# Attention on one Trainium2 core: the causal mask added to the diagonal score blocks by VectorE instead of by identity matmuls

## The chip, the cores and the metric

The kernel runs on one core of a Trainium2 chip. The metric is device time in microseconds (us), the median of several runs. The core has TensorE (PE, matmuls into PSUM), VectorE (DVE), ScalarE (ACT), GpSimd (POOL) and SyncE (SP), which issues the DMAs. Each works through its own program in order, and they meet at semaphores.

## The reference

Two pre-layernorm blocks on x of 4 x 512 x 512: a gated linear recurrence, a feed-forward layer of 2048, causal attention, and a layer with eight low-rank experts of which two are chosen per row. The part that is changed is the attention:

```
scores = einsum('bqhd,bkhd->bhqk', xq, xk) * scale          # 16 query heads, 4 key heads, 128 wide
causal_add = triu(full((S, S), -2.3819763e+38), k=1)        # S = 512
probs  = softmax(scores + causal_add)
x      = x + einsum('bhqk,bkhd->bqhd', probs, xv).reshape(B, S, 2048) @ Wo
```

The query block of 128 rows number qb needs the keys of blocks 0 to qb. Of these only the last, the diagonal block, has masked entries.

## The kernel before, in words

The stages follow one another: recurrence, feed-forward, attention, experts. Each f32 operand is held as two f16 parts, hi and lo, so every product is three matmuls (`mm3`, lines 343 to 345).

Attention has 16 steps (`att_step(it)`), one for each pair of key head and batch. A step has four query heads, h = 0 to 3, and the order of the work on every engine is written out by hand. "Head 1 of step 4" below is it = 4, h = 1. Steps 0, 1, 14 and 15 are written out, the others run in loops. In steps 1, 14 and 15 the layernorm of another batch is worked in between the heads.

On PE a step runs in this order: scores of head 0; the query projection of head 2; the weighting of the values for head 2 of the step before (`weigh_v`); the value projection (`values`); scores of head 1; query projection of head 3; `weigh_v` for head 3 of the step before; the key projection of the next step; scores of head 2; `weigh_v` for head 0; the next step's first query; two quarters of the output projection of the step before (`att_back(it - 1, 0)` and `(it - 1, 1)`); scores of head 3; the third quarter; `weigh_v` for head 1; the next step's second query; the last quarter.

Scores of a head go to three PSUM banks (`S_TILES`): query block 3 to bank 2, blocks 2 and 0 to bank 3, block 1 to bank 4. After the three matmuls of a query block a fourth, on line 481, adds the mask to its diagonal 128x128 columns, as identity times mask. The banks are used by every head; `scores` of the next head waits until the exponentials of the last have read them (`s_exp`).

From there a head goes through all engines. DVE takes the row maxima (line 1102) and makes the negated, scaled maximum `sneg` (line 1104). ACT makes the exponentials (line 786) and their high half (line 795). POOL makes the low half (line 1347). The SP queue turns both halves with two DMA transposes into pT (line 289), which `weigh_v` needs a good head later. DVE normalises the output of `weigh_v` (line 1116), ACT and POOL split it (lines 801 and 1353), and SP turns it into aoT (line 297), behind the pT transposes of a later head: in `flip_ao(it - 1, 3)` behind those of head 1. `att_back(it - 1, 0)` waits for it.

Between the heads the engines share other work. DVE multiplies each new query or key by the rotary tables (`rotate`, lines 1092 to 1094), POOL adds the halves (line 1327), ACT makes the high half (line 775), POOL the low half (line 1333). For the values ACT makes the high half as soon as PE has them (line 817) and DVE the low half (line 1139); on DVE this stands just ahead of the maxima of head 1.

The mask is a bf16 tile `causal` of 128 x 128 in SBUF. Semaphore `s_ready` counts score banks, three for each head, `s_max` maxima, four for each head.

Of the kernel before, what the change touches and what calls it, by code (L numbers as in the profile page):

```python
# [31 lines left out]
P = 128  # L32
# [37 lines left out]
ALU = mybir.AluOpType  # L70
# [10 lines left out]
def cols(t, start, n):  # L81

    return t[:, start:start + n] if isinstance(start, int) else t[:, bass.ds(start, n)]


def need(eng, sem, count):

    if not (isinstance(count, int) and count <= 0):
        eng.wait_ge(sem, count)
# [22 lines left out]
def k_at(it):  # L112

    return (it % 2) * L


def build(nc, x_in, w_in, gnw_in, bias_in, gate_b_in, rope_in, tri_in, ident_in, mask_in, out):
    ctx = ExitStack()
    with ctx:
        def sb(name, n, dt=f32, parts=P):  # L120
            return ctx.enter_context(nc.sbuf_tensor(name, [parts, n], dt))

        def sem(name):
            return ctx.enter_context(nc.semaphore(name))
# [14 lines left out]
        ident, causal = sb("ident", P, f16), sb("causal", P, bf16)  # L139
# [45 lines left out]
        q_h, q_l = w_h[:, Q_HOME:V_HOME], w_l[:, Q_HOME:V_HOME]  # L185
        v_h, v_l = w_h[:, V_HOME:SLOT1], w_l[:, V_HOME:SLOT1]
        k_h, k_l = w_h[:, K_HOME:W_COLS], w_l[:, K_HOME:W_COLS]


        bank = [ctx.enter_context(nc.psum_tensor(f"bank{i}", [P, L], f32)) for i in range(8)]  # L190
# [25 lines left out]

        rp_ready, rp_read, rp_sum, rp_hi, rp_lo = (sem(n) for n in ("rp_ready", "rp_read", "rp_sum", "rp_hi", "rp_lo"))
        v_ready, v_hi, v_lo = sem("v_ready"), sem("v_hi"), sem("v_lo")
        s_ready, s_max, s_neg, s_exp, s_inv = (sem(n) for n in ("s_ready", "s_max", "s_neg", "s_exp", "s_inv"))
        p_hi, p_lo = sem("p_hi"), sem("p_lo")  # L220
        pT_in = [sem("pT_in0"), sem("pT_in1")]
        y_flipped = sem("y_flipped")
# [15 lines left out]
        S_TILES = ((2, ((3, 0),)), (3, ((2, 0), (0, 3 * P))), (4, ((1, 0),)))  # L238
# [101 lines left out]
        def _(pe):  # L340
            def mm3(dst, ah, al, bh, bl, first, last):

                nc.tensor.matmul(dst, ah, bh, start=first, stop=False)  # L343
                nc.tensor.matmul(dst, ah, bl, start=False, stop=False)  # L344
                return nc.tensor.matmul(dst, al, bh, start=False, stop=last)  # L345
# [125 lines left out]
            def scores(it, h):  # L471
                G = GH * it + h
                pe.wait_ge(rp_lo, 5 * it + h + 2)
                for i, (bk, parts) in enumerate(S_TILES):
                    need(pe, s_exp, 4 * G - (3, 1, 0)[i])
                    for qb, at in parts:
                        n = (qb + 1) * P
                        qs = slice(h * L + qb * P, h * L + (qb + 1) * P)
                        mm3(bank[bk][:, at:at + n], q_h[:, qs], q_l[:, qs], cols(k_h, k_at(it), n), cols(k_l, k_at(it), n), True, False)

                        i_ = nc.tensor.matmul(bank[bk][:, at + qb * P:at + n], ident[:, :], causal[:, :], start=False, stop=True)  # L481
                    i_.then_inc(s_ready, 1)

            def weigh_v(it, h):
# [42 lines left out]
            def att_step(it, prev=True, following=True):  # L527


                T = 5 * it + 3  # L530
                scores(it, 0)
                pe.wait_ge(rp_read, T - 1)
                query(it, 2, 0)
                if prev:
                    weigh_v(it - 1, 2)
                pe.wait_ge(rp_read, T)
                values(it)
                scores(it, 1)
                pe.wait_ge(rp_read, T + 1)
                query(it, 3, 0)  # L540
                if prev:
                    weigh_v(it - 1, 3)
                if following:
                    yT_there(N_ATT + (it + 1) % B if isinstance(it, int) and it < 2 else N_ATT + B - 2)
                    pe.wait_ge(w_lo, FIRST_ATT_CHUNK + 4 * ((it + 1) // B) + 4)
                    pe.wait_ge(v_lo, it + 1)
                    key(it + 1, 1)
                scores(it, 2)
                pe.wait_ge(v_lo, it + 1)
                weigh_v(it, 0)  # L550
# [355 lines left out]
        def _(dve):  # L906
# [189 lines left out]
            def maxima(G, h):  # L1096

                o = (h % 2) * NT
                for i, (bk, parts) in enumerate(S_TILES):
                    dve.wait_ge(s_ready, 3 * G + i + 1)  # L1100
                    for qb, at in parts:
                        nc.vector.reduce_max(smax[:, o + qb:o + qb + 1], bank[bk][:, at:at + (qb + 1) * P], AX.X).then_inc(s_max, 1)  # L1102
                dve.wait_ge(s_max, 4 * G + 4)
                nc.vector.tensor_scalar(sneg[:, o:o + NT], smax[:, o:o + NT], -SCORE, LOG_S_P, ALU.mult, ALU.add).then_inc(s_neg, 1)  # L1104

# [20 lines left out]
            def att_step(it, ln=None, ln_b=None, norm=None, prev=True, following=True):  # L1126
# [3 lines left out]
                X = X_ATT + NT * (it - 1)  # L1130
                last_b = (b + 3) % B
                maxima(G, 0)
                need(dve, rp_lo, T)
                rotate(T, 0, 0)
# [6 lines left out]
                if ln is not None:  # L1141
                    ln_lo_part(ln, ln_b, (0, 1))
                maxima(G + 1, 1)
                rotate(T + 1, 1, 0)
                recip(G + 1, 1)
# [4 lines left out]
                if ln is not None:  # L1150
                    ln_lo_part(ln, ln_b, (2, 3))
                maxima(G + 2, 2)
                ao_part(it, 0)
                if following:
# [335 lines left out]
```

## Time and profile before

| | us |
|---|---|
| median of three runs (1521.95 to 1522.64) | 1522.22 |
| profiled execution | 1526.8 |
| its span, first to last instruction | 1525.0 |
| attention, first to last mask matmul | 735.0 to 1393.5 |
| PE busy in the span | 1447.0 |
| DVE busy in the span | 871.1 |

The profile is of one execution. Times are from the start of its span. A matmul is pipelined: the duration in a row is longer than the distance from its start to the next start, and its end is modelled. PEld is PE's loading of weights, which overlaps the matmul before. What stands in brackets behind a row of the timeline is how long the engine had been idle before it and what ended that. `issue` there is a wait that the profile has no releaser for.

### The profile page before, as it was taken

To read this page: it belongs to the slowest core of one execution; us is meant where nothing else is said; L and a number is where in the kernel's file an instruction comes from. 1 tells how busy PE (TensorE), PEld (TensorE's weight loads), DVE (VectorE), ACT (ScalarE), POOL (GpSimd) and SP (SyncE) were. 2 spreads that over 40 slices of the span, in tenths; PEclk is the share of its full clock that TensorE was granted. 3 is DMA by queue.
4 is the path that set the end of the run, shared out by engine and by line. 5 is a ranking of instruction groups with operands and counts; after the bars stand their busy time and mean duration, and the time that the engine had idled before them with its cause. 6 is when DMAs were issued, how large, how long until landed. Compare 5 with 4: busy or idle time off the path is not lost.

```text
span 1525.0 us, 28523 instructions
## 1 busy us (share of the span) xinstructions
PE 1447.0 (95%) x9472; PEld 776.5 (51%) x9472; DVE 871.1 (57%) x1525; ACT 571.4 (37%) x1172; POOL 523.8 (34%) x422
## 2 busy tenths in 40 slices
PE   6899999999999999999879999999999999988778
PEld 3444444444444444444546566665666666655334
DVE  5778763333323333555767566666666666776763
ACT  4454442212221121232445544554554455444210
POOL 1232220000000000000666667667666666664420
PEclk9999999999999999999999999999999999999889
DMA  6100001000100000000266555455555555555002
GB/s 237 42 1 21 21 21 42 21 21 21 41 21 21 21 29 26 18 17 18 60 124 115 101 112 95 99 107 114 100 103 113 108 101 107 110 103 108 16 29 83
DMA packets 260093, 101.64 MB, mean 67 GB/s; under 512 B 250192, under 2 KB 250192, under 8 KB 260048
## 3 DMA queue, kind: packets, MB, share of 16 engines
q1 hardware_dynamic: 260048, 101.06, 30.0%
q8 instruction: 26, 0.43, 0.1%
q14 instruction: 19, 0.16, 0.0%
HBM read 34.97 MB, written 4.19 MB: 26 GB/s over the span
## 4 chain that ended last, share of the span: by engine, by line
PE 77%; issue 7%; POOL 6%; DVE 5%; ACT 3%; DMA 1%; SPq 0%; POOLq 0%; DVEq 0%; ACTq 0%
PE bank L343 26%; PE bank L345 25%; PE bank L344 25%; POOL p_hl L1347 2%; POOL r_cos L1327 2%; PE bank L374 1%; POOL ao_hl L1353 1%; DVE y_l L945 1%; ACT y_h L685 1%; POOL w_l L1333 1%; PE bank L481 1%; ACT p_e L786 1%; ACT w_h L775 1%; DVE stats L919 0%; DMA stage<-w_in 0%
## 5 line engine op out<-in xcount | busy, mean ns | idle before, releaser
L343 PE MATMUL bank<-yT_h,w_h 128*128 (+1 forms) x1040 | 398.1, 383 | 11.7 <-DVE u L1012 8.3
L345 PE MATMUL bank<-yT_h,w_l 128*128 (+1 forms) x1040 | 398.1, 383 | 0.0
L344 PE MATMUL bank<-yT_l,w_h 128*128 (+1 forms) x1040 | 398.0, 383 | 0.0
L1347 POOL TENSOR_TENSOR p_hl<-p_e,p_hl 128x512 f16<-128x512 f32 (+1 forms) x128 | 176.9, 1404 | 179.6 <-ACT p_hl L795 179.4
L1299 POOL TENSOR_TENSOR rstd<-var,minus_half 128x4 f32<-128x4 f32 x16 | 18.1, 1128 | 532.5 <-DVE var L927 532.3
L343 PEld LDWEIGHTS bank<-yT_h,w_h 128*128 (+1 forms) x1040 | 102.4, 98 | 131.9 <-issue 11.1
L345 PEld LDWEIGHTS bank<-yT_h,w_l 128*128 (+1 forms) x1040 | 102.5, 99 | 123.9 <-issue 4.2
L1062 DVE SCALAR_TENSOR_TENSOR gated<-bank,silu_g 128x512 f32<-128x512 f32 x64 | 44.2, 691 | 209.0 <-PE bank L345 208.7
L786 ACT ACTIVATE p_e<-bank,sneg 128x512 f32<-128x512 f32 (+3 forms) x256 | 131.3, 524 | 83.3 <-DVE sneg L1104 83.3
L975 DVE SCALAR_TENSOR_TENSOR x<-bank,x 128x512 f32 (+1 forms) x128 | 88.3, 690 | 129.1 <-PE bank L345 128.8
L344 PEld LDWEIGHTS bank<-yT_l,w_h 128*128 (+1 forms) x1040 | 102.4, 98 | 112.4 <-issue 3.9
L753 ACT ACTIVATE silu_g<-bank 128x512 f32<-128x512 f32 x64 | 38.1, 595 | 295.3 <-PE bank L345 295.3
L775 ACT ACTIVATE w_h<-r_cos 128x512 f16<-128x512 f32 (+1 forms) x80 | 50.5, 631 | 219.4 <-POOL r_cos L1327 219.4
L1327 POOL TENSOR_TENSOR r_cos<-r_cos,r_sin 128x512 f32<-128x512 f32 x80 | 102.9, 1287 | 35.5 <-DVE r_sin L1094 35.5
L343 PE MATMUL bank<-w_h,pT 128*128 (+1 forms) x640 | 111.3, 220 | 1.9 <-DVE ao_n L1116 1.7
L344 PE MATMUL bank<-w_l,pT 128*128 (+1 forms) x640 | 111.2, 220 | 0.0
L345 PE MATMUL bank<-w_h,pT 128*128 (+1 forms) x640 | 111.1, 220 | 0.0
L1333 POOL TENSOR_TENSOR w_l<-r_cos,w_h 128x512 f16<-128x512 f32 (+1 forms) x80 | 92.5, 1157 | 52.3 <-ACT w_h L775 52.3
L1102 DVE TENSOR_REDUCE smax<-bank 128x1 f32<-128x512 f32 (+3 forms) x256 | 109.3, 481 | 1.7
L343 PE MATMUL bank<-w_h,aoT 128*128 (+1 forms) x256 | 98.7, 386 | 9.4 <-issue 5.3
L1092 DVE TENSOR_TENSOR r_cos<-bank,rope_c 128x512 f32<-128x512 f32 x80 | 55.2, 690 | 78.2 <-PE bank L345 71.3
L344 PE MATMUL bank<-w_l,aoT 128*128 (+1 forms) x256 | 98.7, 385 | 0.0
(122 smaller groups left out, 2854.6 us busy)
## 6 DMA issues: line engine op xcount, KB each, us to landing
stage<-w_in SPq DMA_DIRECT2D x21, 768.0 KB, 4.4
stage<-w_in SPq DMA_DIRECT2D x20, 640.0 KB, 5.2
out<-x SPq DMA_DIRECT2D x4, 1024.0 KB, 4.3
x<-x_in SPq DMA_DIRECT2D x3, 1024.0 KB, 9.4
pT<-p_hl SPq DMA_TRANSPOSE x128, 3.7
x<-x_in SPq DMA_DIRECT2D x4, 256.0 KB, 3.7
aoT<-ao_hl SPq DMA_TRANSPOSE x64, 3.4
rope_c<-rope_in SPq DMA_DIRECT2D x1, 256.0 KB, 9.7
```

The source lines that it names most:

```text
L343: nc.tensor.matmul(dst, ah, bh, start=first, stop=False)
L344: nc.tensor.matmul(dst, ah, bl, start=False, stop=False)
L345: return nc.tensor.matmul(dst, al, bh, start=False, stop=last)
L775: nc.scalar.activation(dst, r_cos[:, half * L:(half + 1) * L], ACT.Copy).then_inc(rp_hi, 1)
L786: nc.scalar.activation(p_e[:, e + Q_OFF[qb]:e + Q_OFF[qb] + n], bank[bk][:, at:at + n], ACT.Exp, scale=SCORE, bias=sneg[:, o + qb:o + qb + 1],
L975: nc.vector.scalar_tensor_tensor(out=xb, in0=bank[banks[t]][:, :], scalar=scale, in1=xb, op0=ALU.mult, op1=ALU.add).then_inc(x_new, 1)
L1062: nc.vector.scalar_tensor_tensor(out=gated[:, j * L:(j + 1) * L], in0=bank[2 + j % 2][:, :], scalar=PROJ * S_G, in1=silu_g[:, s], op0=ALU. ...
L1092: nc.vector.tensor_tensor(r_cos[:, s], bank[bk][:, :], rope_c[:, :], ALU.mult)
L1102: nc.vector.reduce_max(smax[:, o + qb:o + qb + 1], bank[bk][:, at:at + (qb + 1) * P], AX.X).then_inc(s_max, 1)
L1327: nc.gpsimd.tensor_tensor(r_cos[:, s], r_cos[:, s], r_sin[:, s], ALU.add).then_inc(rp_sum, 1)
L1333: nc.gpsimd.tensor_tensor(lo, r_cos[:, s], hi, ALU.subtract).then_inc(rp_lo, 1)
L1347: nc.gpsimd.tensor_tensor(pair[:, :, 1, :], p_e[:, e + lo:e + hi].rearrange("p (k c) -> p k c", c=P), pair[:, :, 0, :], ALU.subtract).then ...
```

## The change

`scores` no longer issues the mask matmul, so the third matmul of `mm3` closes the group. DVE adds the mask to the four diagonal blocks of each head, in place in PSUM, counted by a new semaphore `s_masked`. A bank's maxima wait for its masks. The order on DVE is: mask of bank 2, masks of bank 3, maximum of bank 2, mask of bank 4, maxima of bank 3, maximum of bank 4. The rest is as it was.

```diff
@@ scores @@
-                        mm3(bank[bk][:, at:at + n], q_h[:, qs], q_l[:, qs], cols(k_h, k_at(it), n), cols(k_l, k_at(it), n), True, False)
-
-                        i_ = nc.tensor.matmul(bank[bk][:, at + qb * P:at + n], ident[:, :], causal[:, :], start=False, stop=True)
+                        i_ = mm3(bank[bk][:, at:at + n], q_h[:, qs], q_l[:, qs], cols(k_h, k_at(it), n), cols(k_l, k_at(it), n), True, True)
                     i_.then_inc(s_ready, 1)
@@ maxima @@
                 o = (h % 2) * NT
-                for i, (bk, parts) in enumerate(S_TILES):
+                def mask(i):
+                    bk, parts = S_TILES[i]
                     dve.wait_ge(s_ready, 3 * G + i + 1)
                     for qb, at in parts:
+                        diagonal = bank[bk][:, at + qb * P:at + (qb + 1) * P]
+                        nc.vector.tensor_tensor(diagonal, diagonal, causal[:, :], ALU.add).then_inc(s_masked, 1)
+
+                def largest(i, masked):
+                    bk, parts = S_TILES[i]
+                    dve.wait_ge(s_masked, 4 * G + masked)
+                    for qb, at in parts:
                         nc.vector.reduce_max(smax[:, o + qb:o + qb + 1], bank[bk][:, at:at + (qb + 1) * P], AX.X).then_inc(s_max, 1)
+
+                mask(0)
+                mask(1)
+                largest(0, 1)
+                mask(2)
+                largest(1, 3)
+                largest(2, 4)
                 dve.wait_ge(s_max, 4 * G + 4)
```

## Rows read from the trace of the kernel before

**Rows 1.** Page, part 1: busy us (share of the span) and instructions.

```profile
PE 1447.0 (95%) x9472; PEld 776.5 (51%) x9472; DVE 871.1 (57%) x1525; ACT 571.4 (37%) x1172; POOL 523.8 (34%) x422
```

**Rows 2.** Three stretches: length, busy us of each engine, granted clock, DMA share, GB/s.

```profile
798.06:801.46 3.40, 3.40 (x9) 1.18 (x10) 3.40 (x6) 0.00 (x0) 1.25 (x1) 0.51 0.38 77
1339.16:1342.56 3.40, 3.40 (x16) 1.65 (x17) 3.37 (x7) 0.25 (x1) 0.77 (x1) 1.00 0.38 77
900.00:950.00 50.00, 50.00 (x441) 31.90 (x440) 31.52 (x60) 25.38 (x63) 32.54 (x27) 1.00 0.52 101
```

**Rows 3.** Groups by form, 730 to 1450 us: busy us, mean ns | idle before.

```profile
L481 PE MATMUL bank<-causal,ident 128*128 128x128 bf16 x256 | 56.9, 222 | 0.0
...
L1102 DVE TENSOR_REDUCE smax<-bank 128x1 f32<-128x512 f32 x64 | 43.6, 682 | 0.5
...
L1102 DVE TENSOR_REDUCE smax<-bank 128x1 f32<-128x384 f32 x64 | 35.2, 550 | 1.3
...
L1102 DVE TENSOR_REDUCE smax<-bank 128x1 f32<-128x256 f32 x64 | 26.4, 413 | 0.0
...
L1102 DVE TENSOR_REDUCE smax<-bank 128x1 f32<-128x128 f32 x64 | 17.9, 279 | 0.0
```

**Rows 4.** Timeline of PE, step 4: start, duration, line, operation.

```profile
901.34 0.22 PE L481 MATMUL bank<-causal,ident 128*128 128x128 bf16 x1
901.40 0.38 PE L343 MATMUL bank<-yT_h,w_h 128*128 x1
```

**Rows 5.** Timeline of DVE, head 1 of step 4.

```profile
910.45 0.69 DVE L1139 SCALAR_TENSOR_TENSOR w_l<-bank,w_h 128x512 f32 x1 [3.29 <-ACT w_h L817]
911.05 1.67 DVE L1102 TENSOR_REDUCE smax<-bank 128x1 f32<-128x512 f32 x4
912.76 0.17 DVE L1104 TENSOR_SCALAR sneg<-smax 128x4 f32<-128x4 f32 x1
```

**Rows 6.** Timeline of ACT, POOL and the SP queue, same head.

```profile
909.61 0.60 ACT L817 ACTIVATE w_h<-bank 128x512 f32 x1 [1.71 <-PE bank L345]
...
915.85 2.76 POOL L1347 TENSOR_TENSOR p_hl<-p_e,p_hl 128x512 f16<-128x512 f32 x2 [3.27 <-ACT p_hl L795]
...
920.16 1.60 SPq L297 DMA_TRANSPOSE aoT<-ao_hl  x1
```

**Rows 7.** Timeline of weight loads, first of `att_back`, steps 3, 4, 12, 13.

```profile
883.05 0.10 PEld L343 LDWEIGHTS bank<-w_h,aoT 128*128 x1 [0.36 <-issue]
...
924.15 0.10 PEld L343 LDWEIGHTS bank<-w_h,aoT 128*128 x1 [0.32 <-issue]
...
1252.85 0.10 PEld L343 LDWEIGHTS bank<-w_h,aoT 128*128 x1 [0.31 <-issue]
...
1293.77 0.10 PEld L343 LDWEIGHTS bank<-w_h,aoT 128*128 x1 [0.18 <-issue]
```

**Rows 8.** Timeline of PE: waits in attention, and step 4 for comparison.

```profile
788.40 0.38 PE L343 MATMUL bank<-w_h 128*128 128x512 f16 x1 [1.84 <-ACT p_e L786]
...
798.06 0.59 PE L343 MATMUL bank<-w_h,aoT 128*128 128x512 f16 x1 [3.03 <-issue]
...
841.97 0.39 PE L343 MATMUL bank<-w_h,aoT 128*128 x1 [0.96 <-DMA aoT<-ao_hl]
...
924.17 0.38 PE L343 MATMUL bank<-w_h,aoT 128*128 x1
...
1339.16 0.39 PE L343 MATMUL bank<-w_h,aoT 128*128 x1 [3.11 <-DMA aoT<-ao_hl]
...
1376.78 0.59 PE L343 MATMUL bank<-w_h 128*128 128x512 f16 x1 [6.05 <-ACT p_e L786]
```

**Rows 9.** Timeline of ACT: waits in the first and the last steps.

```profile
741.09 0.69 ACT L786 ACTIVATE p_e<-bank,sneg 128x512 f32<-128x512 f32 x1 [2.06 <-DVE sneg L1104]
...
747.85 0.63 ACT L775 ACTIVATE w_h<-r_cos 128x512 f16<-128x512 f32 x1 [2.87 <-POOL r_cos L1327]
...
1375.86 0.69 ACT L786 ACTIVATE p_e<-bank,sneg 128x512 f32<-128x512 f32 x1 [2.87 <-DVE sneg L1104]
```

More of the change, by code:

```diff
@@ L218, in build @@
         v_ready, v_hi, v_lo = sem("v_ready"), sem("v_hi"), sem("v_lo")
-        s_ready, s_max, s_neg, s_exp, s_inv = (sem(n) for n in ("s_ready", "s_max", "s_neg", "s_exp", "s_inv"))
+        s_ready, s_masked, s_max, s_neg, s_exp, s_inv = (sem(n) for n in ("s_ready", "s_masked", "s_max", "s_neg", "s_exp", "s_inv"))
         p_hi, p_lo = sem("p_hi"), sem("p_lo")
```

## The prediction, made before the changed kernel was run

> **What bounds the kernel now.** The page comes first: TensorE (PE) is busy for 95% of the span and VectorE (DVE) for 57% [rows 1]. Taken alone that says that anything moved from PE to DVE is a gain. The change lies in the attention stage alone, from about 735 to 1400 us, so the second view is the table by stretch: in the middle of that stage PE is busy for 50.00 of 50 us, DVE for 31.52 [rows 2]. By that table the stage is PE's.
>
> It isn't quite. The third view is the timeline of one steady step (step 4, about 900 to 941 us), followed from where ScalarE (ACT) takes up the value block until PE reaches the output projection `att_back` of the step before, which reads aoT. The chain in it is: ACT splits off the high half at 909.61, for which it had waited 1.71 us on PE; DVE makes the low half at 910.45 and then the maxima of head 1 from 911.05, 1.67 us for the four, and the negated maximum at 912.76 [rows 5, 6]; ACT makes the exponentials and the high half of the probabilities; GpSimd (POOL) starts their low half at 915.85, having waited 3.27 us for that; the SP queue flips them and behind them, at 920.16, the block of aoT that `att_back` waits for [rows 6]. PE starts on it at 924.17, with no idle time in front [rows 8].
>
> Whether that "no idle" means slack is told by the weight loads, which I read fourth. PE loads the weights of a matmul while the one before still runs. In step 4 the load for the first aoT matmul came at 924.15, 0.02 us ahead of the matmul, its loader having sat idle 0.32 us. The same stands in the ten steps from 3 to 12 (first and last of them at 883.05 and 1252.85); in step 2 the transfer was late and PE stood 0.96 us [rows 7, 8]. So in ten of the eleven steady periods between 841.97 and 1293.92 the aoT transfer lands with about 0.02 us to spare. PE looks full, and the chain through the maxima of head 1 is exactly as long as PE's work beside it. Only step 13 has more: its load came at 1293.77, 0.15 us early [rows 7] for a matmul due at 1293.92. The mean of the eleven is 0.03 us of slack.
>
> At both ends of the stage the chain rules openly. PE waits at 788.40 for exponentials, at 798.06 and 841.97 for aoT, at 1339.16 for aoT (3.11 us), at 1376.78 for exponentials (6.05 us) [rows 8].
>
> **What goes: 256 mask matmuls.** The profile gives each 222 ns [rows 3], but matmuls are pipelined; from the start of one (901.34) to the start of the next matmul (901.40) it is 0.056 us [rows 4]. 16 per step are 0.89 us, 256 are 14.2 us; this is the whole gain to be had. Their weight loads run beside the matmuls and go for nothing.
>
> **What comes: 256 additions on DVE, and three waits per head.** Each adds a 128x128 block in PSUM to the mask in SBUF, and writes PSUM. No row shows DVE writing PSUM, nor an addition of this size. The nearest is the maximum over a 128x128 block in PSUM, 279 ns [rows 3]. The four maxima of a head add up to 682+550+413+279 = 1924 ns by their means, but the four together take 1.67 us [rows 3, 5]: each overlaps its neighbour by about 0.085 us, so one more costs 0.195. An operation on PSUM and SBUF together (0.69 us at 910.45, the next start 0.60 later [rows 5]) overlaps in the same way. So a head costs 0.78 us from below by this row, and from above, with no overlap and 0.03 us between, 4 x 0.31 = 1.24. The far lower end is sneg, an operation on four columns: 0.17 us [rows 5], less the same overlap 0.085, or 0.34 a head; nothing of 128 columns comes near it. I take **0.81 us a head**, next to the 128x128 row. The new waits are on DVE's own masks, ordered so that other masks or maxima lie between a mask and its reader; I cost them at nothing. Behind them on DVE are only the maxima, sneg and later rotations; were they not covered, they belong to the upper end.
>
> The Trainium skill would price this higher: in "VectorE: DVE Perf Modes", section "The DRAIN you can't avoid", the next operation does not start before the pipeline is empty, and its section on the errata has (N+151)/0.96 ns for an fp32 addition, an estimate of 291 ns each, 1.16 us a head. By that the sum below would be about +16 us. The rows of the four maxima speak against a full drain between such operations.
>
> DVE itself stays well below full: 64 heads x 0.81 = 52 us more, in a stage where it idles 18 of 50 us [rows 2]. What counts is only where the maxima lie on the path. Call the price of a head a = 0.81.
>
> 1. Entry, to the aoT wait at 841.97. Three of the first heads pass a on to the chain: head 0 of step 0 (ACT waits 2.06 us for sneg before the exponentials at 741.09) and heads 1 and 2 of step 1. Such waits of ACT stand ahead of eight heads in the entry and the end together; the first and the last are shown [rows 9]. The others hide it: in head 1 of step 0 ACT waits for POOL's rotated query (2.87 us ahead of 747.85) [rows 9], which moves with the chain, and the maxima are done meanwhile. PE's savings before 841.97 only lengthen its waits. **+3a = +2.43.**
> 2. Steady, 11 periods from 841.97 to 1293.92. From `att_back` to the end of the next `values` PE does its own work, with the scores of heads 3 and 0 in it: 8 masks fewer, -8 x 0.0555 = -0.444. From there the chain of head 1 is a longer, less the slack: +0.81 - 0.03. The masks of heads 1 and 2 that PE no longer has lie beside that chain and give nothing but a longer wait. Sum per period +0.336, **11 periods +3.7**. The period is 41.1 us now ((1252.85 - 924.15) / 8 [rows 7]). Break-even is a = 0.47.
> 3. PE then runs freely to about 1310 with one more head: -0.22. From there the layernorm of the next stage stands between the heads on DVE, and the chain runs maxima, exponentials, POOL, high half, layernorm, maxima. Heads 0 and 1 of step 14 lie on it, up to the wait at 1339.16: +1.62. Head 2 of step 14 and heads 0 and 1 of step 15 follow, up to 1376.78: +2.43 (the last at 1375.86, 2.87 us of ACT waiting for sneg [rows 9]). The last four masks of PE: -0.22. **+3.61.**
>
> In all 19a - 5.65 = **+9.7 us**. The profiled execution has a span of 1525.0 us and took 1526.8, so its successor would have about 1534.7 and 1536.5. The three timed runs have a median of 1522.22, 4.6 below the profiled one; adding the same 9.7 gives **1532 us**, 0.64% slower.
>
> One thing sits beside the sum. The wait at 841.97 grows from 0.96 to about 2.9 us (0.96 + 2.43 for the chain, less the 2a = 1.62 that PE is itself late by from 788.40 on, plus 20 masks of 0.0555 that it has not between). Behind the 3.03 us wait at 798.06 the granted clock was 0.51 for 3.4 us, the lower level, 1.2 GHz; behind the 3.11 us at 1339.16 it was 1.00 [rows 2, 8]. Were it to fall at 841.97 as at 798.06, 3.4 us at half speed would add about 1.7. The same at 1339.16 is covered by the later wait at 1376.78. Steady waits of about 1.2 us (a + 0.444 - 0.03) are shorter than the 1.84 us at 788.40, after which the matmul shows 0.38 as at 924.17 [rows 8], and should cost no clock.
>
> **Rivals.**
> Faster: the slack is really there, and the late weight loads are only how PE's queue orders them. Then PE sets the pace: 11 x 16 x 0.0555 = -9.8 in the steady part instead of +3.7; with entry and end as above (+2.43 + 3.61) that is -3.7, 1518.5 us. For it: PE is busy 50.00 of 50. Against it: ten steps with the same 0.02 us, and two with real waits for the same transfer. It decides if the load of the first aoT matmul still comes without a pause. Chance 0.10.
> Dearer masks: additions to PSUM do not overlap, or the waits on DVE's own results stop it; a = 1.12 (4 x 0.28 from the 279 ns row, end to end) to 1.24, +15.6 to +17.9, about 1539. For it: no row shows such a write. Against: both nearest rows overlap. Chance 0.13.
> Cheap or covered: a near 0.5, or the delays at the ends partly swallowed, as in head 1 of step 0. With a = 0.5 the sum is +3.9, with 0.34 +0.8; around 1525. Chance 0.10, half of it within 0.2%.
> The forecast itself, 1528 to 1536, has 0.67.
>
> **Numbers.** 0.2%, 3 us, is about what can be told from no change here. Slower 0.67 + 0.13 + 0.05 = 0.85, same 0.05, faster 0.10. The range 1525 to 1541 takes in the cheap and the dear masks and leaves the faster case out.
>
> **What would show it.** Right: PE waits for aoT about 1.2 us in every step from 3 to 13; start to start of `att_back` 41.4 us against 41.1; each mask about 0.28 us, with the stretch from the first mask to the last maximum about 2.5 us in head 1; PE's busy share lower, DVE's up by 50 us or more. The waits at 1339.16 and 1376.78 later by 7.5 and 10 us. Wrong: steps of 40.2 us without a wait for aoT (the faster rival), masks that start 0.3 us apart (the dear one), or an entry up to 841.97 that moves by nothing.

## The result: slower by 1%, and the profile after

Median of the kernel after 1536.94 us (1535.06 to 1538.24, four runs), beside it 1522.2 us for the kernel before: a ratio of 1.0096, 95% interval 1.0078 to 1.0113. That is +14.7 us; the forecast had +9.7 and 1532. The kernel before was timed again beside the experiments, on three chips, with medians of 1524.71, 1523.87 and 1522.70 us (23, 19 and 11 times); set against those, 1536.94 would be 12.2 to 14.2 us more, but the kernel after was not timed beside them. The profiled execution after took 1538.1 us with a span of 1536.3.

First the engines. The page's line of busy time, after:

```profile
PE 1437.2 (94%) x9216; PEld 762.0 (50%) x9216; DVE 932.7 (61%) x1781; ACT 568.5 (37%) x1172; POOL 523.6 (34%) x422
```

Against [rows 1] PE lost its 256 matmuls, and DVE gained 256 operations and 62 us. Both did what the change says, and the time went the other way from PE's busy time.

The price of the masks stands in the groups by form of the attention stage (busy us, mean ns):

```profile
L1102 DVE TENSOR_TENSOR bank<-bank,causal 128x128 f32<-128x128 f32 x251 | 63.5, 291 | 6.6 <-PE bank L345 6.1
...
L1108 DVE TENSOR_REDUCE smax<-bank 128x1 f32<-128x512 f32 x63 | 43.0, 683 | 0.4
```

A mask alone is 291 ns, and the maxima cost what they cost before [rows 3]. How masks and maxima lie together is in the timeline of DVE, head 1 of step 4 (start, duration, idle before in brackets):

```profile
913.56 0.69 DVE L1152 SCALAR_TENSOR_TENSOR w_l<-bank,w_h 128x512 f32 x1 [3.26 <-ACT w_h L815]
914.17 0.69 DVE L1102 TENSOR_TENSOR bank<-bank,causal 128x128 f32<-128x128 f32 x3
914.76 0.68 DVE L1108 TENSOR_REDUCE smax<-bank 128x1 f32<-128x512 f32 x1
915.36 0.29 DVE L1102 TENSOR_TENSOR bank<-bank,causal 128x128 f32<-128x128 f32 x1
915.56 1.08 DVE L1108 TENSOR_REDUCE smax<-bank 128x1 f32<-128x384 f32 x3
916.67 0.24 DVE L1117 TENSOR_SCALAR sneg<-smax 128x4 f32<-128x4 f32 x1
```

Three masks take 0.69 us together, so they start 0.20 us apart, and the fourth delays the next maximum by 0.20. From the start of the first mask to the start of sneg it is 2.50 us; from the first maximum to sneg it was 1.71 [rows 5]. The price of a head is a = 0.79 us, DVE stands no longer ahead of sneg than before (0.03 us, before 0.04), and the new waits cost nothing. The Trainium skill, "VectorE: DVE Perf Modes", has (N+151)/0.96 ns for such an addition (its section on the errata), 291 ns: this trace agrees to the nanosecond. The Trainium skill, same page, section "The DRAIN you can't avoid", lets the next operation start only when the pipeline is empty, which, taken as the whole duration, would set the masks 0.29 us apart; the same section adds that an operation that isn't held starts earlier. The trace shows 0.20, which agrees with that addition.

Now PE's timeline, the first aoT matmul of steps 2, 4 and 13, the first score matmul of head 2 in step 14, aoT in step 14, the scores and aoT in step 15:

```profile
843.77 0.61 PE L343 MATMUL bank<-w_h,aoT 128*128 x1 [2.61 <-DMA aoT<-ao_hl]
...
928.11 0.39 PE L343 MATMUL bank<-w_h,aoT 128*128 x1 [1.12 <-DMA aoT<-ao_hl]
...
1301.31 0.39 PE L343 MATMUL bank<-w_h,aoT 128*128 x1 [1.12 <-DMA aoT<-ao_hl]
...
1338.45 0.61 PE L343 MATMUL bank<-w_h 128*128 x1 [2.66 <-ACT p_e L784]
1348.71 0.61 PE L343 MATMUL bank<-w_h,aoT 128*128 x1 [2.66 <-DMA aoT<-ao_hl]
...
1388.66 0.59 PE L343 MATMUL bank<-w_h 128*128 128x512 f16 x1 [7.50 <-ACT p_e L784]
1398.88 0.38 PE L343 MATMUL bank<-w_h,aoT 128*128 128x512 f16 x1 [2.15 <-issue]
```

Where there was no idle time in front of aoT [rows 8], there is now 1.1 us, in each of the eleven steps from 3 to 13. The load of the same matmul in step 4, which came after 0.32 us of idle [rows 7], now comes after 1.61:

```profile
928.11 0.10 PEld L343 LDWEIGHTS bank<-w_h,aoT 128*128 x1 [1.61 <-issue]
```

The idle time in a row counts from the modelled end of the matmul ahead, so it is shorter than the delay. In step 4 the matmul ahead of aoT starts 1.50 us earlier, and lasts 0.38 by its row, where two such matmuls without a wait start 0.22 apart: PE is 1.28 late.

```profile
926.61 0.38 PE L345 MATMUL bank<-yT_h,w_l 128*128 x1
```

Start to start of `att_back` between 886.65 and 1301.31, ten periods, is 41.47 us. Before it was 41.09.

Last the granted clock. The table by stretch of the kernel after, 3.4 us behind five of PE's waits, and the steady 50 us (length, busy time by engine, PEclk, DMA share, GB/s):

```profile
799.00:802.40 3.40, 3.40 (x9) 1.19 (x10) 3.40 (x8) 0.00 (x0) 1.27 (x1) 0.51 0.38 77
843.77:847.17 3.40, 3.40 (x10) 1.32 (x11) 1.09 (x3) 1.75 (x3) 3.34 (x3) 0.57 0.28 55
1348.71:1352.11 3.40, 3.40 (x9) 1.35 (x10) 3.40 (x9) 0.00 (x0) 0.73 (x1) 0.54 0.47 80
1398.88:1402.28 3.40, 3.40 (x10) 1.26 (x11) 3.35 (x11) 0.61 (x2) 0.00 (x0) 0.61 0.38 78
1431.36:1434.76 3.40, 3.40 (x16) 1.56 (x17) 3.06 (x11) 0.02 (x1) 0.00 (x0) 1.00 0.00 0
900.00:950.00 50.00, 48.88 (x389) 29.25 (x387) 36.89 (x80) 23.26 (x59) 33.08 (x27) 1.00 0.53 105
```

At four `att_back`s the clock was near half, the lower level of 1.2 GHz, and the first half of the block took 6.8 to 7.0 us instead of 5.35. Before, that was so at 798.06 and not at 1339.16 [rows 2]. In the steady part the clock stayed at 1.00 through all the 1.1-us waits, and PE worked 48.88 of 50 us where it had worked 50.00 [rows 2].

### The profile page after: what moved, and what is told of

Same layout as the page of the kernel before. It is cut to its first block, busy times and chain, and to the rows that moved or that the text cites. A ratio compares the mean times of both kernels' runs of the same rounds, so it can differ in the third digit from the quotient of the medians.

```text
span 1536.3 us, 28355 instructions
## 1 busy us (share of the span) xinstructions
PE 1437.2 (94%) x9216; PEld 762.0 (50%) x9216; DVE 932.7 (61%) x1781; ACT 568.5 (37%) x1172; POOL 523.6 (34%) x422
## 4 chain that ended last, share of the span: by engine, by line
PE 45%; issue 23%; POOL 20%; ACT 6%; DVE 5%; DMA 1%; POOLq 1%; SPq 0%; DVEq 0%; ACTq 0%
PE bank L343 15%; PE bank L345 14%; PE bank L344 14%; POOL r_cos L1340 6%; POOL p_hl L1360 5%; POOL ao_hl L1366 4%; POOL w_l L1346 3%; ACT w_h L773 2%; PE bank L374 1%; DVE y_l L943 1%; ACT y_h L683 1%; ACT p_e L784 1%; DVE sig_o L1007 0%; POOL g_sq L1325 0%; DVE stats L917 0%
## 5 line engine op out<-in xcount | busy, mean ns | idle before, releaser
L343 PE MATMUL bank<-w_h,aoT 128*128 (+1 forms) x256 | 99.9, 390 | 23.1 <-DMA aoT<-ao_hl 17.5
L1108 DVE TENSOR_REDUCE smax<-bank 128x1 f32<-128x512 f32 (+3 forms) x256 | 112.6, 481 | 0.4
L345 PE MATMUL bank<-w_h,aoT 128*128 (+1 forms) x256 | 99.2, 387 | 0.0
```

## The experiments

Two theories run through them. The chain theory is that of the prediction: in the steady part the time is PE's own stretch from `att_back` to the end of `values` and then the chain through head 1's maxima to aoT. The rivals are that PE sets the pace alone, and that what costs is simply the 62 us more work on VectorE.

**The kernel before, again** (no edit).

> The kernel before, unchanged, with a second profile. Both theories expect the same time, 1522 us within 0.2%. Open is where the 4.6 us lie by which the first profiled execution (1526.8) stood above the timed ones. If the profile of this run stands near 1522, and the stage after the attention or the waits at 798 and 1418 us (after which the granted clock was near half) look otherwise, the difference between executions is a matter of clock falls; if it is again 1526 to 1527, recording costs that much.

1522.72 us, ratio 0.9993 (0.9982 to 1.0004). Its profiled execution took 1522.94 with a span of 1521.1, among its unprofiled ones (1520.98 to 1526.3), so recording is not what made the 1526.8. 3.9 us lie between the two profiles of one program. The table by stretch of this one:

```profile
840.59:843.99 3.40, 3.40 (x16) 1.64 (x17) 2.50 (x5) 3.16 (x9) 1.93 (x2) 1.00 0.03 5
1416.43:1419.83 3.40, 3.40 (x16) 1.56 (x17) 3.06 (x11) 0.01 (x1) 0.00 (x0) 1.00 0.00 0
```

The same stretch of the first profile, for comparison:

```profile
1418.03:1421.43 3.40, 3.40 (x9) 1.20 (x10) 3.09 (x10) 0.02 (x1) 0.00 (x0) 0.50 0.00 0
```

The last `att_back` ran at half clock in the one (12.77 us for its four blocks) and at full clock in the other (10.52). That is 2.25 of the 3.9; another 1.05 is a shorter way from 798 to the first wait for aoT of step 2, 0.4 each come from an earlier start of the stage and from the stretch ahead of the last block. This profile stands at the median of its own twelve runs, so it is the control below. Its steady period is 41.104 us ((1292.72 - 881.68) / 10).

**Removal alone.**

```diff
-    i_ = nc.tensor.matmul(bank[bk][:, at + qb * P:at + n], ident[:, :], causal[:, :], start=False, stop=True)
     (scores closed by mm3(..., True, True); VectorE's maxima as before)
```

> No mask at all: the PE mask matmuls are gone and VectorE takes the maxima as before (the diagonal blocks stay unmasked, so this kernel leaves out the causal mask). It is the removal half of the change alone. Chain theory: of the 16 x 0.0555 = 0.89 us per steady period only the 8 masks between att_back and the end of values count, -0.444 per period, 11 periods -4.9, and -0.44 at the end: about 1517; att_back periods of 40.64 us, and waits for aoT of about 0.4 us in steps 3 to 13. Theory that PE sets the pace: all 16 masks count, periods of 40.2 us, no waits for aoT, -10 to -14, 1508 to 1512.

1522.1 us, ratio 0.9982 (0.9972 to 0.9992): 14 us of PE's work are gone and 2.7 us come of it. The aoT matmul of step 5:

```profile
961.99 0.39 PE L343 MATMUL bank<-w_h,aoT 128*128 x1 [0.36 <-issue]
```

A wait of 0.36 us has appeared where there was none, though nothing was added. By the starts PE is 0.52 us late (0.74 from the matmul ahead instead of 0.22). The period is 40.70, -0.40, as the chain theory had it (40.64), not the 40.2 of PE's pace; the 0.52 taken off leaves 40.18, which is that pace. The total came out 5 us above the expected 1517, and the table by stretch says why:

```profile
1332.63:1336.03 3.40, 3.40 (x9) 1.31 (x10) 3.37 (x7) 0.25 (x1) 0.77 (x1) 0.53 0.38 77
1380.52:1383.92 3.40, 3.40 (x9) 1.27 (x10) 2.50 (x7) 1.46 (x5) 0.00 (x0) 0.54 0.40 82
1413.38:1416.78 3.40, 3.40 (x9) 1.16 (x10) 3.09 (x10) 0.01 (x1) 0.00 (x0) 0.50 0.00 0
```

The clock fell at three places of the end where the control kept it; the last two of the stretches tabled below are 1.84 and 2.35 us longer.

**Addition alone.**

```diff
+    i_ = nc.tensor.matmul(bank[bk][:, at + qb * P:at + n], ident[:, :], zeros[:, :], start=False, stop=True)
     (otherwise the kernel after; POOL sets the tile of zeros once, at the start)
```

> The addition half of the change alone: VectorE adds the mask as in the kernel after, and PE keeps its 256 matmuls, with a block of zeros in place of the mask. Chain theory: +0.79 - 0.03 per steady period (41.086 to 41.85 us), 11 periods +8.4, entry +2.4, end about +4, and 1 to 3 us for clock falls behind longer waits: 1537 to 1541, some 2 to 4 above the kernel after at most; the wait for aoT in a steady step about 0.76 us. Theory that PE sets the pace in the steady part: its work per period is that of before, so only entry and end cost, about 1529. Theory that VectorE's total work costs: as the kernel after, or 14 us of PE's work more.

1539.61 us, ratio 1.0095 (1.0081 to 1.011), inside what was expected. In step 5, the matmul ahead and the first of aoT:

```profile
968.69 0.38 PE L345 MATMUL bank<-yT_h,w_l 128*128 x1
969.69 0.39 PE L343 MATMUL bank<-w_h,aoT 128*128 x1 [0.62 <-DMA aoT<-ao_hl]
```

The wait looks shorter than the 0.76 expected; by the starts, 1.00 us instead of 0.22, PE is 0.78 late. The period is 41.884, +0.78, the whole price of one head. The two halves add up: -0.40 + 0.78 = +0.38, and the kernel after has +0.36 against this control and +0.38 against the first profile.

**The change in steps 2 to 13 alone.**

```diff
+    on_dve = not (isinstance(it, int) and it in (0, 1, NKV * B - 2, NKV * B - 1))
     (where not: the mask matmul on PE, no mask and no wait for it on VectorE;
      PE's loop, which had step 14 in it, ends with step 13, and step 14 is written out)
```

> The change in steps 2 to 13 alone: VectorE masks there, PE masks as before in steps 0, 1, 14 and 15. Chain theory: +0.38 per period over 11 periods, +4.2, the wait at 841.97 later by 0 or by 0.8 (which tells whether head 1 of step 2 lies on the chain there), nothing at the end: 1526 to 1527; the rest of the loss of the kernel after, some 10 us, then comes from 16 of its 64 heads. Theory that VectorE's total work costs: three quarters of the loss of the kernel after, 1533.

1531.26 us, ratio 1.004 (1.0026 to 1.0053), above the 1526 to 1527. The total alone would speak for the rival's 1533. The trace doesn't. It has +4.2 over the eleven periods, nothing up to aoT of step 1 and nothing in step 14, where the kernel after has +1.5 and +2.1. Up to aoT of step 2 it has +0.9 against this control and -0.15 against the first profile, so whether head 1 of step 2 lies on the chain there can't be told. The remaining 3.6 us come later, where this kernel has its masks on PE: 2.2 of them behind 1422.76, where the clock fell once more:

```profile
841.38:844.78 3.40, 3.40 (x16) 1.64 (x17) 1.36 (x4) 1.73 (x3) 3.36 (x3) 1.00 0.29 55
1422.76:1426.16 3.40, 3.40 (x9) 1.20 (x10) 3.09 (x10) 0.02 (x1) 0.00 (x0) 0.50 0.00 0
```

and 1.4 between 1343 and 1423. Of these, 0.6 lie in the sixteen transposes just ahead of 1422.76, where the clock had fallen already; from their first start to the aoT matmul it is 2.81 us instead of the control's 2.22:

```profile
1419.95:1422.76 2.81, 1.65 (x16) 1.41 (x17) 1.83 (x6) 1.12 (x2) 0.00 (x0) 0.55 0.02 6
```

The other 0.8 I can't place. The first of the two rows above this one matters too. It stands behind a wait longer than that of the kernel after at the same place, and the clock stayed at 1.00:

```profile
841.38 0.39 PE L343 MATMUL bank<-w_h,aoT 128*128 x1 [3.00 <-DMA aoT<-ao_hl]
```

The stretches of these kernels against the control, in us, from the starts of the same matmuls (first score matmul of the stage, first aoT matmul of steps 1, 2, 13, 14, 15, aoT at the very end, end of the span):

```
stretch                     control   removal  addition  steps 2-13  after
start of the stage           733.40     -0.85      0.00       -0.07  -0.25
to aoT of step 1              64.33     -0.09     +1.55       -0.04  +1.52
to aoT of step 2              42.86     +0.30     +1.92       +0.90  +1.91
eleven periods               452.13     -4.46     +8.60       +4.16  +5.41
to aoT of step 14             45.28     -0.27     +2.19       -0.03  +2.12
to aoT of step 15             47.41     +0.48     +2.39       +0.82  +2.76
to the last aoT               31.02     +1.84     -0.01       +0.59  +1.46
to the end                   104.67     +2.35     +0.06       +2.17  +0.27
span                        1521.1      -0.7     +16.7        +8.5   +15.2
```

**The same change where the chain is short.**

```diff
-    eng.dma_start_transpose(pT[...].rearrange("p (j q) -> p j q", q=P), p_hl[...])
+    eng.dma_start(pT[...], p_hl[...])
     (the same for aoT and for the six layernorm blocks; in the kernel before and in the kernel after)
```

> The kernel before with plain copies by DMA in place of the transposing ones that flip the probabilities, the attention output and six layernorm blocks (the transposition is left out, the data moved are the same). It is the base for the next kernel. A plain copy is expected to land sooner than the 3.4 to 3.7 us of the flips and not to hold the queue for 1.5 us each, so the chain through head 1's maxima gets shorter by 1 us or more and PE's own work is left as the limit: att_back periods of 41.06 us with no wait for aoT, its first weight load more than 1 us early.

> The kernel after with the same plain copies (the transposition is left out): the same change as in the case, made where the chain is short. Chain theory: if the chain has more than 0.78 - 0.40 + 0.49 = 0.9 us to spare in plain_before, all 16 masks that leave PE count and the addition counts nowhere: periods of 40.17 us, -0.89 each, 11 periods -9.8; entry and end, where the heads on VectorE still lie on the chain, +2 to +7; faster than plain_before by 3 to 8 us. Theory that VectorE's total work costs: the same loss as in the case, slower than plain_before by 10 us or more.

A copy of aoT lands 2.3 us after its issue (median of the traces), the flip took 3.4. In the base the chain is out of the way. Its weight load in step 4:

```profile
920.07 0.10 PEld L341 LDWEIGHTS bank<-w_h,aoT 128*128 x1
```

No idle time, 0.22 us ahead of the matmul at 920.29, which is one matmul ahead; that it would come 1 us early was a wrong idea of the loader, for the copy itself had landed 2.09 us ahead of the matmul. In steps 3 to 13 of the kernel after, where PE waits for aoT, it starts 0.57 us behind the landing, so 1.5 us were to spare here. The period is 41.081 us. That is PE's own pace, and the kernel before stands at 41.09 to 41.10: its chain and PE's work were equally long to 0.02 us, as the weight loads had said. The landings say the same: in steps 3 to 12 of the control aoT lands 0.57 to 0.62 us ahead of its matmul.

With the change the period is 40.33, -0.75: the sign of the steady part has turned, with the same additions on VectorE. The steady 50 us, in the base and then in the changed one:

```profile
900.00:950.00 50.00, 50.00 (x444) 31.97 (x443) 31.35 (x60) 24.93 (x62) 33.66 (x27) 1.00 0.31 112
```

```profile
900.00:950.00 50.00, 49.88 (x427) 31.13 (x426) 36.59 (x80) 25.72 (x65) 33.59 (x27) 1.00 0.30 105
```

DVE works 36.59 of 50 us here and 36.89 in the kernel after; there a period costs 0.38 more than before, here 0.75 less. VectorE's total work is not what costs. The full -0.89 isn't reached, since in every other step PE again stands 0.11 to 0.20 us ahead of aoT, by the starts 0.27 to 0.36:

```profile
921.51 0.10 PEld L341 LDWEIGHTS bank<-w_h,aoT 128*128 x1 [0.61 <-issue]
```

That is 0.15 us a period on the mean; taken off it leaves 40.18, PE's pace without masks. What PE waits for is aoT once more: in each of these steps it starts 0.57 us behind the landing, in the others 0.77 to 0.82. What makes the chain longer in them stands in the rows of DVE and POOL, head 1 of steps 4 and 5:

```profile
911.08 0.75 DVE L1115 TENSOR_SCALAR sneg<-smax 128x4 f32<-128x4 f32 x1
910.64 1.16 POOL L1344 TENSOR_TENSOR w_l<-r_cos,w_h 128x512 f16<-128x512 f32 x1 [0.80 <-ACT w_h L771]
...
951.57 0.20 DVE L1115 TENSOR_SCALAR sneg<-smax 128x4 f32<-128x4 f32 x1
950.59 1.16 POOL L1344 TENSOR_TENSOR w_l<-r_cos,w_h 128x512 f16<-128x512 f32 x1 [0.80 <-ACT w_h L771]
```

In the even steps 4 to 12 sneg takes 0.73 to 0.78 us, in the odd ones up to 11 0.20 to 0.23, and each time it ends 0.02 to 0.03 us behind POOL's operation. With the longer sneg the copy of aoT is issued 0.5 us later after the `att_back` before (37.6 us against 37.1). That POOL holds it is read from these ends; no run moved the one away from the other. In total the two kernels are equal, 1518.54 and 1518.57 us, where 3 to 8 were expected: the eleven periods give 8.4 us and the stage starts 0.8 sooner (span for span, 1516.9 and 1516.6), and entry (+3.5), end (+3.9) and a clock fall at the last aoT (+1.5) take them back.

**The masks beside the chain only.** First a base whose chain is as long as that of the kernel before, by letting the queue wait for one copy before the next:

```diff
+    eng.wait_ge(pT_in[h % 2], min(64 * NKV * B, 64 * it + (64 if h < 2 else 96)))   # ahead of the copy of ao_hl
```

> plain_before, with the queue waiting for each copy of probabilities to land before it issues the copy of the attention output behind it (the transposition is left out here too), which lengthens the chain again by the landing of one copy, some 2 us. A base with a chain between that of plain_before and that of the kernel before. If it is longer than PE's work, there are waits for aoT and periods above 41.1 us; if shorter, periods of 41.06 us and a weight load that comes early by what is to spare.

1525.08 us, ratio to the kernel before 1.0011 (1.0 to 1.0021), period 41.088, and the weight load of step 4 as in [rows 7], 0.02 us ahead of the matmul at 922.14:

```profile
922.12 0.10 PEld L342 LDWEIGHTS bank<-w_h,aoT 128*128 x1 [0.31 <-issue]
```

Then, on that base, masks on VectorE for heads 0, 2 and 3 of steps 2 to 13, and the low half of the values behind head 1's maxima:

```diff
+    on_dve = not (isinstance(it, int) and it in (0, 1, NKV * B - 2, NKV * B - 1)) and h != 1
     ...                                                    (step 14 written out on PE, as above)
-    dve.wait_ge(v_hi, it + 1)
-    nc.vector.scalar_tensor_tensor(out=cols(v_l, ...), ...).then_inc(v_lo, 1)
     maxima(it, 1)
+    dve.wait_ge(v_hi, it + 1)
+    nc.vector.scalar_tensor_tensor(out=cols(v_l, ...), ...).then_inc(v_lo, 1)
```

> On the base of plainw_before (plain copies, the transposition is left out), whose steady step is that of the kernel before: period 41.09 us, first aoT weight load 0.02 us ahead of its matmul. Masks on VectorE only for heads 0, 2 and 3 of steps 2 to 13, on PE for head 1 and in steps 0, 1, 14 and 15; and VectorE's low half of the values, with its wait for ScalarE's high half, moved from in front of head 1's maxima to behind them. Chain theory: 144 of the 256 additions stay on VectorE and cost nothing, since they lie beside the chain; the chain is shorter by 0.4 to 0.6 us; PE sets the pace with 12 masks fewer, -12 x 0.0555 = -0.67: periods of 40.4 us without a wait for aoT, 11 periods -7.4, 5 to 9 us faster than plainw_before. If moving the low half gives nothing: periods of 40.70 us with waits of 0.35 us, -4.3. If the maxima of other heads than 1 lie on the chain too: 41.0 to 41.5 us. Theory that VectorE's total work costs: slower than plainw_before by half of the loss of the kernel after, 7 us.

1516.35 us (1514.35 to 1518.01), a ratio of 0.995 (0.9933 to 0.9967) to the kernel before beside it; its base had 1.0011, so it is 0.6% faster than its base, some 9 us, give or take 3 by the two intervals, at the upper end of what was expected. The two ran on different chips; the spans of their profiles are 6.7 us apart, 1.3 of which come from an earlier start of the stage. The period is 40.41, -0.68 against -0.67 forecast, and there is no wait for aoT. In step 4 the weight load of the matmul at 919.48:

```profile
919.27 0.10 PEld L342 LDWEIGHTS bank<-w_h,aoT 128*128 x1
```

How that comes about is in DVE's timeline, head 1 of the step and then head 2:

```profile
905.78 1.85 DVE L1117 TENSOR_REDUCE smax<-bank 128x1 f32<-128x512 f32 x4 [2.89 <-PE bank L481]
907.67 0.17 DVE L1128 TENSOR_SCALAR sneg<-smax 128x4 f32<-128x4 f32 x1
907.97 0.69 DVE L1166 SCALAR_TENSOR_TENSOR w_l<-bank,w_h 128x512 f32 x1
...
915.91 0.69 DVE L1108 TENSOR_TENSOR bank<-bank,causal 128x128 f32<-128x128 f32 x3
```

The maxima of head 1 now wait for PE's scores and for nothing else, and 144 masks of other heads lie where PE's wait for aoT doesn't reach. How much of it the moved low half gives was not taken apart; had it given nothing, 40.70 with waits of 0.35 us was expected. The move has its own price in step 1, where the layernorm makes DVE late: PE stands 4.64 us for the low half there.

```profile
786.44 0.58 PE L342 MATMUL bank<-yT_h,w_h 128*128 128x512 f16 x1 [4.64 <-DVE w_l L1166]
```

The aoT matmul of step 1 comes 1.9 us later than in the base for it (66.15 us after the start of the stage, the base 64.25), that of step 2 is level again (106.90 in both).

## Why the prediction was right, and what it mis-sized

The total was right with some luck. 1536.94 lies above the 1528 to 1536 that the prediction gave its own mechanism; it lies in the range of 1525 to 1541 because that takes in the dear masks, which did not come. The mechanism was right. Against the control the 15.2 us exceed the sum of 9.7 by the clock falls (2.9), the end (1.3), the entry (1.0) and the periods (0.3).

- *What bounds the kernel.* Right, and now shown from both sides. Without its masks PE waits (0.36 us of idle); with a shorter chain the period stays at 41.08. Two limits lay on each other, so the removal gave less than half of what it took from PE, and the addition was paid in full. The slack of 0.03 us on the mean holds: 0.00 to 0.05 in steps 3 to 12 of the control by the landings.
- *a = 0.81 us.* 0.79 in the trace, 0.78 per period in the addition alone. The drain rule's 1.16 did not come. The section of the Trainium skill behind it, "The DRAIN you can't avoid" in "VectorE: DVE Perf Modes", excepts operations that aren't held, which the prediction left out. The overlap of neighbours, read from the four maxima, carried over to an operation that no row of before had shown. Behind the masks sneg itself takes 0.24 us instead of 0.17, which the prediction did not see (last section).
- *Entry, +3a.* +2.4 against the first profile ((843.77 - 733.15) - (841.97 - 733.76)), +3.4 against the control, which got through step 1 a microsecond sooner. Up to aoT of step 1 it is 2a in the kernel after and in the addition alone, and nothing in the removal, as the prediction had it. Which head is the third stays open: the microsecond by which two executions of one kernel differ at that wait is as large as its price.
- *Steady, +0.336 per period.* +0.36 to +0.38. The price was right; the removal was worth 0.40 instead of 0.444. Eleven periods +4.0 without the clock. The wait of about 1.2 us shows as 1.1 of idle and is 1.28 by the starts.
- *End, +3.61.* The mis-sized mechanical term: +2.12 to the aoT wait of step 14 (forecast -0.22 + 1.62), +2.76 to that of step 15 (+2.43 - 0.22). The addition alone has +2.19 and +2.39 there. In step 14 nearer three heads than two are on the chain, and which is the third wasn't tried. The waits that were to come 7.5 and 10 us later came 9.55 and 11.88 later.
- *The clock "beside the sum".* The other mis-sized term, and the larger one. The prediction named the fall at 841.97 and its price, 1.7, and left it out of the sum. It came (0.57, +1.42 in that period). A second came at 1398.88 (0.61, +1.46), behind a wait of 2.15 us that the prediction did not look at. The one at 1348.71 went into the 7.50 us of waiting behind it, as was said of 1339.16. Together 2.9 us, against a control that had neither.
- *The step from span to time* took the forecast from the profiled execution to the median without asking what made the difference. Part of it was one more clock fall (2.25 us) in the execution that was profiled. The sum was not hurt by it, but "4.6 us below" was no constant.

By stretch, the 15.2 us between the two profiles are entry 3.4, periods 4.0, end 4.9, clock falls 2.9.

The rivals: "faster" needed the slack to be real, and the shortened chain shows that rival at work (-0.75 per period) in a kernel where it is real. "Dear masks" gave nearly the measured total from the wrong cause: the masks start 0.20 us apart, not 0.28 to 0.31. "Cheap or covered" fails by the same row, and by the waits at the ends, which moved by more than was forecast.

Not tried: masks on head 1 alone, the low half moved alone, sneg away from POOL's operation, and the masks beside the chain with the transposing copies, so that last version is shown only on its own base. Nor was a wait filled with work to see whether the clock then stays up; that the longer waits cause the falls is argued from their places, not shown. So the periods' part of the loss is shown by experiments; of the end, the third head and the clock are argued.

## What to carry to other kernels

An engine that is busy for 50.00 of 50 us is not thereby the limit: look how early the weight load or the semaphore behind its next foreign input comes, and if it is just in time, two limits lie on each other and work taken from one is worth only what lies ahead of the meeting point (0.40 of 0.89 us here). Measure a wait from start to start, for the idle time in a row counts from a modelled end (0.62 where PE was 0.78 late). Work that moves to an idle engine is paid where the moved piece meets the chain, not by the idle engine's load: all masks cost 0.38 us a period; those of the three other heads, on a base with plain copies and with the low half of the values moved off the chain as well, gave 0.68. Before trusting a difference of a few microseconds, profile the unchanged kernel twice.

## What the hardware showed beside that

- The granted clock behind a wait is not settled by the wait's length. It stayed at 1.00 behind 3.00 us (841.38, steps 2 to 13 alone) and 3.11 us [rows 2, 8], and fell behind 2.61 and 2.15 us in the kernel after. The same program had 0.50 and 1.00 at its last `att_back` in two executions, 2.25 us apart. The Trainium skill, "TensorE: Matmul & The Clock Gate", section "What's actually happening", says that what the chip watches is not tied to the kernel's start, so that the point of transition varies. These two executions (0.50 and 1.00 at one place) agree in that it varies; the reason no run here shows.
- The kernel before, timed 23 times on one chip, ran from 1520.45 to 1527.64 us. At the 1.4 to 2.25 us that the falls cost above, three to five of them would make up these 7.2, an estimate; that they do was not looked at.
- An addition of a 128x128 fp32 block in PSUM, written in place, takes 291 ns and occupies DVE for 0.20 us between neighbours.
- A small DVE operation can last several times longer beside one on POOL. sneg, 128x4, takes 0.17 us in head 1 of steps 3 to 13 of the plain base, and 0.20 to 0.78 in the kernel with the change on that base, where it ends 0.02 to 0.03 us behind an operation of POOL (1.16 us) in all eleven steps. So it does in the kernel after (0.20 to 0.24 us, 0.43 in step 13).
